# Optional slots nested behind the second chunk's products, a second PSUM pair for the second mix, and an operand in two parts

### What is the reference?

```python
# 32 sequences of 64 tokens, 1024 wide; itok_B_0_15 and itok_B_3_7 are ids per sequence
def cond0(x, weights, condition):
    return jnp.einsum('bct,bcd->bdt', x, weights[condition])
def ffn0(x, ...):                       # over xf = x as rows of 1024
    h = relu(layernorm(xf @ gw1.T + gb1) * ln_gamma + ln_beta)
    top_v, top_i = jax.lax.top_k(h @ gw2.T + gb2, 2)
    w = ...                             # softmax of the two, 0 where an expert is over capacity
    tmp = jnp.einsum('ni,eir->enr', xf, lora_A) * w.T[:, :, None]
    return xf @ weight.T + jnp.einsum('enr,ero->no', tmp, lora_B) / 16
def cond1(x, weight, adapter_ids):
    return jnp.einsum('bsi,boi->bso', x, weight[adapter_ids])
def bitlinear(x, w):
    scale = jnp.mean(jnp.abs(w))
    return x @ (jnp.round(jnp.clip(w / (scale + 1e-05), -1.0, 1.0)) * scale).T
def ffn1(x, w_gate, w_up, w_down):      # inner width 2752
    return bitlinear(bitlinear(x, w_gate) * bitlinear(x, w_up), w_down)
x = x + ffn0(cond0(x, cond_w0, itok_B_0_15), ...)
x = x + ffn1(cond1(x, cond_w1, itok_B_3_7), ...)
```

### Which lines change?

Three places change. The products of the second chunk, and on the other engines the work that goes with them, are put ahead of the optional slots, and the three `If`s are nested, so that one test jumps over all of them. The second mix is written to `pair[1]` instead of `pair[0]` and no longer waits for the first one to be read. The operand of the second down step is loaded as parts 0 to 4 and 5 to 10 with a semaphore each, and the products of that step go by these two parts. Two semaphores (`counted`, `mean_done`) become one, `totals_done`.

```diff
+        def mix_pair(t):
+
+            return pair[1 if t == 1 else 0]
...
+        FIRST = 5
...
             def load_products(q, o):
                 wait_if(sp, step_done, q - 1)
+                if q % 18 == 1:
+                    sp.dma_start(ring_b[0][:, 0:FIRST], wb_dram[o][:, 0:FIRST]).then_inc(half_loaded, 16)
+                    sp.dma_start(ring_b[0][:, FIRST:NP], wb_dram[o][:, FIRST:NP]).then_inc(step_loaded[0], 16)
+                    return
                 sp.dma_start(ring_b[(q + 1) % 2], wb_dram[o]).then_inc(step_loaded[(q + 1) % 2], 16)
...
@@ mix(t), TensorE @@
-                wait_if(pe, y_low, t)
+                if t > 1:
+                    pe.wait_ge(y_low, t)
                 for k in range(KC):
-                    mm = pe.matmul(pair[0][:, k * P:(k + 1) * P], x_nat[slot][:, k * P:(k + 1) * P],
+                    mm = pe.matmul(mix_pair(t)[:, k * P:(k + 1) * P], x_nat[slot][:, k * P:(k + 1) * P],
...
@@ gate(t), TensorE @@
-                pe.wait_ge(y_low, t + 1)
+                pe.wait_ge(y_low, max(t + 1, 2))
...
@@ optional slots, TensorE @@
             gate_up(0, 0)
             linear_t(k - 1, 0)
+            gate_up(1, 1)
             pairs = field(pe, F_CUM, NADP - 1, NSLOT)
-            for n in range(k, NSLOT):
-                with pe.If(pairs > n):
-                    if n == k:
-                        pe.wait_ge(prod_done, 1)
-                    linear(n, n % 2)
-                    linear_t(n, n % 2)
+            with pe.If(pairs > k):
+                pe.wait_ge(prod_done, 2)
+                linear(k, (k) % 2)
+                linear_t(k, (k) % 2)
+                with pe.If(pairs > k + 1):
+                    linear(k + 1, (k + 1) % 2)
+                    linear_t(k + 1, (k + 1) % 2)
+                    with pe.If(pairs > k + 2):
+                        linear(k + 2, (k + 2) % 2)
+                        linear_t(k + 2, (k + 2) % 2)
...
@@ down(g), TensorE @@
-                    pe.wait_ge(step_loaded[r], 16 * (q // 2 + 1))
-                    for part in ((range(0, NP - 1), range(NP - 1, NP)) if j == 0 else (range(NP),)):
+                    if j == 1:
+                        pe.wait_ge(half_loaded, 16 * (g + 1))
+                    else:
+                        pe.wait_ge(step_loaded[r], 16 * (q // 2 + 1))
+                    cut = (NP - 1, FIRST, NP)[min(j, 2)]
+                    for part in (range(0, cut), range(cut, NP))[:2 if cut < NP else 1]:
+                        if j == 1 and part[0] > 0:
+                            pe.wait_ge(step_loaded[r], 16 * (q // 2 + 1))
...
-            gate_up(1, 1)
             turn_q(2, 0, 1, (2,))
             pe.wait_ge(slots_done, 1)
...
@@ optional slots, ScalarE @@
             high_z(k - 1)
+            round_q(3, 1, 1)
+            scale_gate(1, 1)
             pairs = field(act, F_CUM, NADP - 1, NSLOT)
...
@@ optional slots, VectorE @@
             low_z(k - 1)
+            turn_a(2, 0)
+            product(1, 1, 0, 0)
             pairs = field(v, F_CUM, NADP - 1, NSLOT)
...
```

More of the change, by code:

```diff
@@ L284, in build_program @@
         gate_std = sem("gate_std")
-        counted = sem("counted")
+        totals_done = sem("totals_done")
         tmpw_transposed = sem("tmpw_transposed")
@@ L304, in build_program @@
         stat_step = sem("stat_step")
-        mean_done = sem("mean_done")
+        half_loaded = sem("half_loaded")
         scales_ready = sem("scales_ready")
@@ L807, in _ @@
                     pe.matmul(pair[1][:, 0:2 * E], ones[:, :], cnt[:, :, :].rearrange("p a b -> p (a b)"),
-                              start=True, stop=True).then_inc(counted, 1)
+                              start=True, stop=True).then_inc(totals_done, 1)
             pe.wait_ge(tmpw_ready, 1)
@@ L907, in _ @@
             pe.wait_ge(x1_ready, NT)
-            pe.matmul(pair[3][:, 0:3], ones[:, :], ssum[:, 0:3], start=True, stop=True).then_inc(mean_done, 1)
+            pe.matmul(pair[3][:, 0:3], ones[:, :], ssum[:, 0:3], start=True, stop=True).then_inc(totals_done, 1)
             linear(k - 4, 1)
@@ L1042, in y_part @@
                 act.wait_ge(y_done, t + 1)
-                high(act_t[:, 0, :, t * P:(t + 1) * P], ps8[0], ACT_SCALE).then_inc(y_high, 1)
+                high(act_t[:, 0, :, t * P:(t + 1) * P], chunked(mix_pair(t)), ACT_SCALE).then_inc(y_high, 1)
             def tmp_part(t):
@@ L1257, in _ @@
             high_z(k - 1)
+            round_q(3, 1, 1)
+            scale_gate(1, 1)
             pairs = field(act, F_CUM, NADP - 1, NSLOT)
[L1259 to L1264, removed]
+            with act.If(pairs > k):
+                copy_z(k, (k) % 2)
+                high_z(k)
+                with act.If(pairs > k + 1):
+                    copy_z(k + 1, (k + 1) % 2)
+                    high_z(k + 1)
+                    with act.If(pairs > k + 2):
+                        copy_z(k + 2, (k + 2) % 2)
+                        high_z(k + 2)
+            for m in range(2, 5):
+                if m > 2:
                     scale_gate(m - 1, (m - 1) % 2)
@@ L1267, in _ @@
                     store_q(2, 0, 1, (2,))
-                if m > 1:
-                    store_q(m + 1, (m + 1) % 2, (m + 1) // 2)
+                store_q(m + 1, (m + 1) % 2, (m + 1) // 2)
                 round_q(m + 2, m % 2, m // 2 + 1)
@@ L1395, in low_y @@
                 v.wait_ge(y_high, t + 1)
-                low(act_t[:, 1, :, t * P:(t + 1) * P], ps8[0], ACT_SCALE, act_t[:, 0, :, t * P:(t + 1) * P])\
+                low(act_t[:, 1, :, t * P:(t + 1) * P], chunked(mix_pair(t)), ACT_SCALE, act_t[:, 0, :, t * P:(t + 1) * P])\
                     .then_inc(y_low, 1)
@@ L1495, in weigh @@
             def weigh():
-                v.wait_ge(counted, 1)
+                v.wait_ge(totals_done, 1)
                 gthen(v.tensor_scalar(okay[:, :, :], pair[1][:, 0:2 * E].rearrange("p (a b) -> p a b", a=2),
@@ L1773, in down @@
                     onto(res[tp + 2][:, 0:H], banks[tp][3]).then_inc(out21_done, 1)
-            v.wait_ge(mean_done, 1)
+            v.wait_ge(totals_done, 2)
             v.tensor_scalar(mean[:, 0:3], pair[3][:, 0:3], 1.0 / (INNER * D), None, ALU.mult).then_inc(stat_step, 1)
@@ L1806, in _ @@
             low_z(k - 1)
+            turn_a(2, 0)
+            product(1, 1, 0, 0)
             pairs = field(v, F_CUM, NADP - 1, NSLOT)
[L1808 to L1811, removed]
+            with v.If(pairs > k):
+                copy_z(k, (k) % 2)
+                low_z(k)
+                with v.If(pairs > k + 1):
+                    copy_z(k + 1, (k + 1) % 2)
+                    low_z(k + 1)
+                    with v.If(pairs > k + 2):
+                        copy_z(k + 2, (k + 2) % 2)
+                        low_z(k + 2)
             v.tensor_copy(z_nat[0][0:1, 0:1], mean[0:1, 0:1]).then_inc(slots_done, 1)
-            for m in range(1, 4):
-                if m > 1:
+            for m in range(2, 4):
+                if m > 2:
                     product(m - 1, (m - 1) % 2, (m - 1) // 2, (m - 1) // 2 % 2)
-                if m > 1:
-                    quantize(m + 2, m % 2, m // 2 + 1)
+                quantize(m + 2, m % 2, m // 2 + 1)
                 if m == 3:
```

### Where does the old version spend its time?

One profiled execution on the slowest core, in us unless ns is written; L12 is line 12 of the kernel. 1 busy time (PEld: TensorE's weight loads), 2 busy tenths in 40 slices (PEclk: granted clock), 3 DMA queues, 4 the chain that ended last, 5 costly groups with the idle time before them and its releaser, 6 DMA issues.

```text
span 1377.5 us, 23462 instructions
## 1 busy us (share of the span) xinstructions
PE 1326.7 (96%) x8864; PEld 843.8 (61%) x8864; DVE 727.0 (53%) x1187; ACT 409.9 (30%) x456; POOL 141.8 (10%) x79
## 2 busy tenths in 40 slices
PE   5999999999999989999999999999999999999998
PEld 4566655454555544555444888844888845888843
DVE  5447656544543347888863455581455571555521
ACT  3445443232322437777720111120111110111100
POOL 3200000000000000000000123310222210233200
PEclk9999999999999999999999999999999999999999
DMA  9899999898829239999674633354544355444344
GB/s 250 283 382 351 352 355 259 250 311 271 238 81 196 87 118 312 335 331 331 208 282 175 226 137 136 143 219 176 194 160 159 123 203 196 169 154 160 138 187 145
DMA packets 171949, 302.48 MB, mean 220 GB/s; under 512 B 99008, under 2 KB 131008, under 8 KB 164064
## 3 DMA queue, kind: packets, MB, share of 16 engines
q1 hardware_dynamic: 159072, 263.76, 57.2%
q10 hardware_dynamic: 11776, 37.14, 7.6%
q0 software_dynamic: 1024, 0.53, 0.2%
HBM read 212.39 MB, written 68.03 MB: 204 GB/s over the span
## 4 chain that ended last, share of the span: by engine, by line
PE 73%; DVE 7%; DMA 6%; issue 5%; ACT 4%; SPq 2%; ACTq 1%; POOL 1%; POOLq 0%; DVEq 0%
PE pair L964 27%; PE pair L1001 15%; PE pair L844 11%; PE pair L762 11%; DMA region_q<-wb_scratch 3%; DMA wb_scratch<-region_q 3%; PE pair L899 2%; PE pair L730 2%; PE pair L677 2%; PE pair L745 2%; ACT region_q L1185 1%; PE pair L780 1%; ACT region_q L1201 1%; DVE region_q L1623 1%; SPq L500 1%
## 5 line engine op out<-in xcount | busy, mean ns | idle before, releaser
L964 PE MATMUL pair<-act_t,region_q 128*128 128x256 f16 x3696 | 404.0, 273 | 0.0
L964 PEld LDWEIGHTS pair<-act_t,region_q 128*128 128x128 f16 x3696 | 361.4, 98 | 42.8
L1001 PE MATMUL pair<-region_q,region_w 128*128 128x512 f16 x1232 | 269.1, 381 | 6.3 <-DMA region_q<-wb_scratch 6.0
L662 POOL TENSOR_TENSOR region_w<-region_q,region_w 128x1792 f32 (+1 forms) x33 | 118.4, 3587 | 1137.2 <-ACT region_w L1210 1137.2
L1001 PEld LDWEIGHTS pair<-region_q,region_w 128*128 128x128 f16 x1232 | 120.3, 98 | 154.0 <-DMA region_q<-wb_scratch 7.9
L844 PE MATMUL pair<-region_w,act_t 128*128 x816 | 181.7, 379 | 3.1 <-DVE act_t L1311 1.6
L762 PE MATMUL pair<-region_w,act_t 128*128 128x512 f16 x768 | 168.5, 379 | 0.0
L899 PE MATMUL pair<-act_t,region_q 128*128 128x512 f16 x704 | 158.6, 385 | 5.1 <-issue 5.1
L1216 ACT ACTIVATE region_q<-pair 128x512 f32<-128x512 f32 x33 | 19.7, 597 | 402.2 <-PE pair L964 402.2
L844 PEld LDWEIGHTS pair<-region_w,act_t 128*128 x816 | 79.8, 98 | 93.3 <-issue 4.3
L1311 DVE SCALAR_TENSOR_TENSOR act_t<-pair,act_t 128x512 f32 (+1 forms) x66 | 61.1, 946 | 142.2 <-ACT act_t L1033 142.1
(11 more groups left out here) (187 smaller groups left out, 1013.6 us busy)
## 6 DMA issues: line engine op xcount, KB each, us to landing
region_q<-wa_scratch SPq DMA_DIRECT2D x33, 1792.0 KB, 7.3
region_q<-wb_scratch SPq DMA_DIRECT2D x28, 1408.0 KB, 6.0
region_q<-in_L_cond_weight SPq DMA_DIRECT2D x40, 512.0 KB, 8.3
w1s_scratch<-region_q ACTq DMA_DIRECT2D x40, 512.0 KB, 5.9
wa_scratch<-region_q SPq DMA_DIRECT2D x22, 896.0 KB, 5.8
region_w<-in_L_ffn_w_gate SPq DMA_DIRECT2D x16, 688.0 KB, 8.8
wb_scratch<-region_q SPq DMA_DIRECT2D x11, 896.0 KB, 4.1
region_q<-in_L_ffn_w_gate SPq DMA_DIRECT2D x19, 512.0 KB, 5.6
```

Source lines behind the costliest of these rows:

```text
L662: pool.tensor_tensor(at(iop[:, 1], u), st[s][:, 0:7], at(iop[:, 0], u), ALU.subtract)\
L964: mm = pe.matmul(bank(s_bank, b)[:, (1 - h) * HALF:(2 - h) * HALF], ring_a[s][:, h, o_a, k], moving[a], start=(opens and h == 1 and k == 0 ...
L1001: mm = pe.matmul(bank(s_bank, b), iop[:, a, p, o_a, tp * P:(tp + 1) * P], ring_b[r][:, p], start=(opens and p == 0 and a == 0), stop=(not ...
```

### What were the times without the change?

| | |
|---|---|
| time, median of 3 runs | 1379.23 us (1375.79 to 1380.08) |
| profiled execution, its own time | 1379.09 us |
| span of the profiled execution | 1377.5 us |
| TensorE matmul busy | 1326.7 us, 96% |
| VectorE busy | 727.0 us, 53% |
| ScalarE busy | 409.9 us, 30% |
| mean granted TensorE clock | 0.996 of full speed |
| DMA over the span | 302.48 MB, mean 220 GB/s |
| slot products (L844) | 816 matmuls, 181.7 us |
| down products (L1001) | 1232 matmuls, 269.1 us; idle before them 6.3 us, 6.0 of it to a DMA from wb_scratch |
| chunk products of the first group (L899) | 704 matmuls, 158.6 us; idle before them 5.1 us, "issue" |

### What was expected?

TensorE, busy 96% of the span, was taken to bound the kernel, so only its idle time and slow clock could be won. 1379.2 - 4.5 (slots) + 0.3 (start) = 1375.0 us; range 1372.4 to 1378.9 us.

### What happened to the run time?

The kernel needs nearly the same time, 0.24% less.

| | before | after |
|---|---|---|
| time, median | 1376.65 us (14 runs) | 1373.35 us (14 runs) |
| ratio after to before | | 0.9976, 95% interval 0.9965 to 0.9987 |
| profiled execution, its own time | 1379.09 us | 1373.68 us |
| its span | 1377.5 us | 1372.0 us |

The change makes the kernel 3.3 us faster, 0.24%.

A forecast was written before the change was run, and what follows sets the result against it.

The forecast's parts named there:

- Three jumps at 1.7 us each: Optional slots: TensorE's 5.12 us pause was put down to three jumps over skipped bodies, about 1.7 us each.
- A pause of 1 to 2 us behind the products: Behind the second chunk's moved products: one jump, partly under the last queued matmuls, costs 1 to 2 us (1.5 counted).
- 0.8 us for a low clock behind the pause: Work after the one jump: low clock may return for up to 1.65 us; 0.8 us was counted.
- the loads, stores and rounding hang on the turn that comes next and move with it: Behind the optional slots: this work follows the next turn, so it moves with it; part of the 4.5 us saved.
- the prediction had 4.5: Optional slots: 6.8 us of pause and slow products, less 1.5 and 0.8, gives 4.5 us saved.
- No gain at the start: Second mix loses its 2.46 us wait, but the gate product waits about 3 us instead of 1.05: no gain.
- The penalty of 0.3 us: Start of the kernel: perhaps a lower clock at the longer gate wait; 0.3 us lost.
- No gain from the operand in two parts: Down products: splitting the second step's operand gains nothing, because the third step's operand is the late one.
- The sum: Whole kernel: 1379.2 - 4.5 + 0.3 = 1375.0 us.

### Why was the prediction right on the time and wrong on how the pause arises?

**The main cause.** The kernel is faster because TensorE no longer stands still for 5.12 us, with nothing queued, while it passes over three optional slot bodies that do not run with these ids. With only the second chunk's products moved ahead of the tests, three flat `If`s kept, the kernel took 1373.62 us against 1377.48 (ratio 0.9968, 0.9954 to 0.9983); with the products moved and the `If`s nested, and nothing else changed, it took 1371.19 us (0.9950, 0.9933 to 0.9967). These two intervals overlap, and from the last slot's transposes to the first down product the two took 187.8 and 188.3 us against 193.4 before. So the order carries the gain, and nothing shows that the nesting adds to it. The products that were moved need nothing of the slots, start within 0.2 us of the last transposes and run at full clock (7.07 us instead of 8.72), and the pause behind them is 3.0 us with flat `If`s and 1.6 us with nested ones.

**Three jumps at 1.7 us each: wrong.** The prediction split the 5.12 us into three jumps, so one jump would have cost a third. With the `If`s nested into one jump and all else as before, the pause was still 4.88 us and the time unchanged (ratio 0.9999, 0.9987 to 1.0010). What counts is the length of the code that is jumped over, not the number of jumps. With three tests kept but each TensorE body cut down to one wait, the pause was zero and the kernel took 1368.02 us against 1378.00 (ratio 0.9922). In the trace of before a block of instructions is loaded at 504.3 us, inside the pause; with the short bodies none is between 500 and 505 us. Over the whole execution that queue fetched 52 blocks before and 50 with TensorE's bodies cut down, which points to TensorE's code. That the engine waits for this fetch fits these runs, but the trace does not say which engine a block is for, and the block lands 2.8 us before the next product, at 507.12 us; what fills these 2.8 us stays open. So this last link is argued and not shown.
The Trainium skill, "Runtime: NRT & Kernel Launch", section on instruction fetch mechanics, states it as a rule: "A taken branch whose target isn't in the current 2-page window forces a DMA fetch of the target page before execution can continue". The pauses of 4.9 and 5.1 us over full bodies and none over short ones agree with it. The Trainium skill, "Advanced Engine Details and Errata", section on control flow timing, gives about 108 ns for a compare and branch; for three that is 0.3 us, an estimate from the page's figure. The kernel with one wait in each body, with three tests and no visible pause, is not at odds with it.

**A pause of 1 to 2 us behind the products: right size, other reason.** It measured 1.62 us. It is not one third of the old one: about 3.3 us of it (4.88 with the nesting alone, less 1.61 with nesting and order) pass while the queued products still run. With three flat tests in the new order 3.03 us stayed visible.

**0.8 us for a low clock behind the pause: too small in the profiled execution, and paid back.** The prediction took a low clock after the new pause at half of the 1.65 us that it cost before (8.72 us for a group that took 7.07 at full clock, 11.8 us later and not eleven). After the pause the next transposes took 2.74 us instead of 1.51 and the next products 8.66 us instead of 7.07, 2.8 us in all, at a granted clock of 0.50 from 514 to 518 us, which is 1.2 GHz. A wait of 1.97 us for VectorE's mark that the slots are done, which the prediction did not have, stands where 1.25 us were waited for ScalarE before; the mark now stands behind VectorE's share of the second chunk, and was set at 513.1 us instead of 506.8. So TensorE was only 1.5 us ahead when it came to the turn behind those products: 524.76 - 501.44 = 23.3 us after the last slot's transposes began, against 525.79 - 500.96 = 24.8 before. But the prediction also said that the loads, stores and rounding hang on the turn that comes next and move with it, and that held. The 24 transposes of that turn began 12.3 us after the last slot's instead of 16.6, 4.3 us earlier. The store of the down weights was issued at 519.59 us instead of 523.97; ScalarE, which waits for it, went on at 527.38 us instead of 531.00; and a later wait of TensorE for ScalarE, 1.85 us with a low clock behind it (8.65 us for products of 7.07), was gone. Timeline before, 496 to 560 us:

```profile
517.53 1.51 PE L883 MATMUL pair<-ident,region_q 128*128 128x128 f16 x24 [1.25 <-ACT region_q L1201]
...
531.00 2.85 ACT L1201 ACTIVATE region_q<-pair 128x1024 f16<-128x1024 int16 x3 [4.32 <-DMA wb_scratch<-region_q]
...
536.05 0.62 PE L883 MATMUL pair<-ident,region_q 128*128 128x128 f16 x8 [1.85 <-ACT region_q L1185]
...
538.01 8.65 PE L899 MATMUL pair<-act_t,region_q 128*128 128x512 f16 x32
```

Timeline after, 486 to 556 us:

```profile
524.76 1.50 PE L893 MATMUL pair<-ident,region_q 128*128 128x128 f16 x24
...
527.38 2.86 ACT L1221 ACTIVATE region_q<-pair 128x1024 f16<-128x1024 int16 x3 [1.73 <-DMA wb_scratch<-region_q]
...
533.01 1.50 PE L893 MATMUL pair<-ident,region_q 128*128 128x128 f16 x24
534.35 7.07 PE L909 MATMUL pair<-act_t,region_q 128*128 128x512 f16 x32
```

From the last slot's transposes to the first down product the stretch went from 193.4 to 188.7 us: 4.7 us saved, where the prediction had 4.5. The total rests on the early turn, 4.3 us, which is near the 4.5 for the reason given. That the low clock cost 2.8 us there, and that TensorE got them back where it would have waited for ScalarE later, the prediction did not have; in that part the agreement is luck.

**No gain at the start: right.** The main product started at 29.88 us instead of 31.94, and the gate products waited 2.42 us instead of 1.05 for their LoRA operand and ran 5.14 us instead of 3.49 at a lower clock (0.51 from 45 to 47 us). The second mix's own PSUM pair alone gave 1377.56 us against 1377.48 (1.0002, 0.9990 to 1.0014). The penalty of 0.3 us that was forecast is too small to be told from none. Nothing shows that the change brings the low clock at the start. With the second mix alone the gate products ran at full clock (3.49 us) behind a wait of 2.53 us; and with the `If`s nested and the start as before, the second mix took 3.48 us where it had taken 2.02.

**No gain from the operand in two parts: right.** Alone it gave 1378.60 us against 1378.00 (0.9998, 0.9987 to 1.0008), and the waits for down operands were 5.8 us against 6.0. The 88 products of the first two steps run without a pause (19.44 us), so the second step's operand has landed while the first is multiplied. The late operand is the third step's, issued behind four residual loads: the wait ends 9.70 us after its issue before and 9.95 us after it with the change. With the `If`s nested alone, and the down loads untouched, these waits were 4.4 us, so the 4.8 us of the whole change are within what they vary by.

**The sum.** A gain of 4.2 us was forecast, from 1379.2 to 1375.0 us; 3.3 us were measured, 1373.35 from 1376.65 (14 executions of each; the 1379.2 was the median of the first three). Of the 5.5 us between the two profiled executions 4.7 lie in the stretch, the start was 0.5 us longer, and the last part, from the first down product on, was 1.3 us shorter, with 1.5 us less of busy time in the down products (267.6 against 269.1 us). That busy time is also 267.6 with only the second mix changed, a kernel that is no faster, and 269.4 with the bodies cut to one wait, the fastest; so it varies from execution to execution and is no effect of the change. What stays open is why the moved products with nested `If`s alone measured a larger gain (0.9950) than the whole change (0.9976). The other two parts are each worth nothing alone, the stretches are alike (188.3 and 188.7 us), the two intervals touch at 0.9965 to 0.9967, and the smaller kernel had only 4 runs; no run tried two parts together.

### What carries over to other kernels?

An optional body that is skipped is not free: here TensorE paid 5 us for jumping over three bodies of 56 matmuls and transposes each, and as much when one test jumped over all of them. Put work that needs nothing of the test between the last thing that does and the test, so that the engine has queued work while the jump is made (some 3.3 us of the pause passed that way here); and keep the code that is skipped short: with TensorE's optional bodies all but empty, the stretch from the last slot to the first down product was a further 3.8 us shorter (184.5 against 188.3 us). That kernel serves only ids without optional slots; it shows the price and is no replacement. Before splitting a load, find out from the issue times which operand the engine waits for: here it was the third step's, and the second's was split.

### What did the runs show that I had not expected?

- The pause over the skipped bodies is 5.12 us with three jumps and 4.88 us with one, and none with three jumps over one wait each.
- Cutting TensorE's three bodies down to one wait each saved more than the pause: 8.9 us between the last slot's transposes and the first down product, of which 5.12 are the pause and 1.65 the low clock behind it (1.2 GHz for the first part of those products, the granted clock of before being 0.51 from 507 to 510 us); the rest goes with a later wait that fell from 1.85 to 0.61 us and the low clock that had followed it (7.07 us for products that had taken 8.65).

The granted clock of before in the two stretches behind the pause (core, window, busy times of the engines, PEclk, DMA share, GB/s):

```profile
507.00:510.00 3.00, 2.88 (x7) 1.04 (x8) 1.51 (x4) 1.78 (x2) 0.00 (x0) 0.51 0.05 15
510.00:512.00 2.00, 2.00 (x9) 0.85 (x8) 0.00 (x0) 0.00 (x0) 0.00 (x0) 0.88 0.00 0
```

- A pause of the same length is not always followed by a low clock: the gate products ran at full clock behind 2.53 us of waiting in one run and at a lower one behind 2.42 us in another.
